# Attention over graph blocks: two chunks at a time, some products on GpSimd, and stage weights loaded ahead

## What was changed

In attention a unit is two chunks (13 units a group, the last of one chunk). ScalarE still makes one exponential a chunk and slope, into a slot of a unit; there are two such slots. VectorE takes the maximum of the two exponentials for a unit, in place. The product with the counts is made by GpSimd for units 2, 4, 6 and 8 (as a minimum and a multiplication), by VectorE for the others; the products have three slots of a unit. The running maxima of the next group are spread over the first 7 units, after the product of their unit (for unit 0 before it); 7 of those of group 1 are made ahead of group 0. The limits are spread by matmuls with a broadcast column as the stationary operand and the identity as the moving one, in place of diagonal matrices that VectorE made; turn, limits and rows come after units 7, 8 and 9. Groups are unrolled. The first group's counts and the masks of group 1 are loaded in the projection stage. The weights of the aggregations are loaded in the stage before the first of them, or in the split ahead of GIN's, and those of all three projections in the second aggregation, where VectorE folds them too, after the first five blocks.

```diff
-    AHEAD = 19
-    E_SLOTS, P_SLOTS = 2, 3
+    UNITS = (NB + 1) // 2
+    AHEAD, LEAD, P_SLOTS = 7, 7, 3
+    POOLS = (2, 4, 6, 8)
...
+        def made(g, u):
+
+            n = sum((v in POOLS) == (u in POOLS) for v in range(u + 1))
+            return (s_pool, g * len(POOLS) + n) if u in POOLS else (s_p, g * (UNITS - len(POOLS)) + n)
...
+        def maxima(g, u):
+
+            first = LEAD if g == 0 else 0
+            left = NB - first
+            return range(first + left * u // AHEAD, first + left * (u + 1) // AHEAD) if u < AHEAD else ()
...
+            @block.gpsimd
+            def _(pool):
+                def body(g, first, last):
+                    for u in POOLS:
+                        done = g * UNITS + u
+                        for c in unit(u):
+                            pool.wait_ge(s_cnt[c // GB], g * 16 + 16)
+                        if done >= P_SLOTS:
+                            pool.wait_ge(s_pv, done - P_SLOTS + 1)
+                        pool.wait_ge(s_x, done + 1)
+                        x = e[:, at_unit(g, u), 0]
+                        pool.tensor_scalar(x, x, 1.0, None, ALU.min)
+                        pool.drain()
+                        pool.tensor_tensor(p[:, done % P_SLOTS], of_unit(x, u), counts_of(u), ALU.mult).then_inc(s_pool, 1)
...
                     for c in range(NB):
+                        u = c // 2
+                        if c % 2 == 0 and g * UNITS + u >= 2:
+                            act.wait_ge(*(made(g, u - 2) if u >= 2 else made(g - 1, UNITS + u - 2)))
...
                 def body(g, first, last):
+                    for u in range(UNITS):
+                        many = len(unit(u))
+                        done = g * UNITS + u
+                        dve.wait_ge(s_e, g * NB + (unit(u)[-1] + 1))
+                        m = at_unit(g, u)
+                        x = e[:, m, 0, 0:many * GW]
+                        dve.tensor_tensor(x, x, e[:, m, 1, 0:many * GW], ALU.max).then_inc(s_x, 1)
+                        if not last and u == 0:
+                            for n in maxima(g, u):
                                 greatest(g + 1, n)
...
+                        if u == 1 and not first:
                             take(g - 1)
+                        if u not in POOLS:
+                            if done >= P_SLOTS:
+                                dve.wait_ge(s_pv, done - P_SLOTS + 1)
+                            dve.wait_ge(s_x, done + 1)
+                            dve.scalar_tensor_tensor(p[:, done % P_SLOTS, :, 0:many * P], of_unit(e[:, m, 0], u), 1.0, counts_of(u),
+                                                     ALU.min, ALU.mult).then_inc(s_p, 1)
+                        if 1 <= u <= 3 and not first:
+                            for j in range(2 * u - 2, min(2 * u, GB)):
+                                settle(g - 1, j)
+                        if not last and u > 0:
+                            for n in maxima(g, u):
+                                greatest(g + 1, n)
...
+                for n in range(LEAD):
+                    greatest(1, n)
...
                 def rows(g):
+                    pe.wait_ge(s_rcol, g + 1)
                     for r in range(2):
                         many, one = spread(r)
-                        pe.matmul(many, ones[:], diag[:, r, 0:4, :], start=True, stop=True, skip_group_check=True)
-                        mm = pe.matmul(one, ones[:], diag[:, r, 4, :], start=True, stop=True, skip_group_check=True)
+                        for j in range(GB):
+                            mm = pe.matmul(many[:, j, :] if j < 4 else one, rcol[:, r, j:j + 1].to_broadcast([P, P]), k.ident[0:P, 0:P],
+                                           start=True, stop=True, skip_group_check=True)
...
+            owns = [Own(nc, gcn, f"g{n}", ins[f"W{n}T"], ins[f"L0_gnn_b{n}"]) for n in (1, 2, 3)]
+            stage_first_split(nc, k, ring, pa, owns)
+            stage_aggregate(nc, k, "g1", ring, False, pa, "gcn", owns[0], out_parts=pb)
+            stage_aggregate(nc, k, "g2", ring, False, pb, "gcn", owns[1], out_parts=pa, then=[p1, p3, p4])
+            stage_aggregate(nc, k, "g3", ring, True, pa, "last", owns[2])
```

More of the change, by code:

```diff
@@ L506, in _ @@
                     ring.load(sp, k, i, i)
+                for own in owns:
+                    own.load(sp)
             @block.scalar
@@ L556, in load, with __init__ @@
         sp.dma_start(self.tile[:, i, :], src).then_inc(self.loaded[i], 16)
+class Own:
+    def __init__(self, nc, ctx, name, w, bias, rb1=None, eps=None):
+        sb, sem = sb_of(nc, ctx), sem_of(nc, ctx)
+        self.wt = sb(f"{name}_w", [128, 2, D], F32)
+        self.brow = sb(f"{name}_bias", [P, D], F32)
+        self.src = [w.rearrange("(h p) n -> p h n", h=2), row_bcast(bias, P, D)]
+        self.into = [self.wt, self.brow]
+        if rb1 is not None:
+            self.rb1row = sb(f"{name}_rb1", [P, D], F32)
+            self.eps1 = sb(f"{name}_eps", [P, 1], F32)
+            self.src += [row_bcast(rb1, P, D), row_bcast(eps, P, 1)]
+            self.into += [self.rb1row, self.eps1]
+        self.many = len(self.src)
+        self.s_w = sem(f"{name}_own")
+    def load(self, sp):
+        for tile, src in zip(self.into, self.src):
+            sp.dma_start(tile[:], src).then_inc(self.s_w, 16)
@@ new lines, with __init__, scratch, load @@
+class Projection:
+    def __init__(self, nc, ctx, name, w, bias, wq, wk, bq=None, bk=None):
+        self.name, self.w, self.bias, self.wq, self.wk, self.bq, self.bk = name, w, bias, wq, wk, bq, bk
+        sb = sb_of(nc, ctx)
+        self.wt = sb(f"{name}_w", [128, 2, D + 2], F32)
+        self.base = sb(f"{name}_base", [P, 2], F32)
+        if bias is not None:
+            self.brow = sb(f"{name}_bias", [P, D], F32)
+            self.bqk = sb(f"{name}_bqk", [P, 2], F32)
+        self.loads = 3 + 3 * (bias is not None)
+    def scratch(self, nc, ctx):
+        sb = sb_of(nc, ctx)
+        self.wqk = sb(f"{self.name}_wqk", [128, 2, D], F32)
+        self.prod = sb(f"{self.name}_prod", [128, 2, 2, D], F32)
+        self.s_w = sem_of(nc, ctx)(f"{self.name}_pw")
+    def load(self, sp):
+        sp.dma_start(self.wt[:, :, 0:D], self.w.rearrange("(h p) n -> p h n", h=2)).then_inc(self.s_w, 16)
+        sp.dma_start(self.wqk[:, 0, :], row_bcast(self.wq, 128, D)).then_inc(self.s_w, 16)
+        sp.dma_start(self.wqk[:, 1, :], row_bcast(self.wk, 128, D)).then_inc(self.s_w, 16)
+        if self.bias is not None:
+            sp.dma_start(self.brow[:], row_bcast(self.bias, P, D)).then_inc(self.s_w, 16)
+            sp.dma_start(self.bqk[:, 0:1], row_bcast(self.bq, P, 1)).then_inc(self.s_w, 16)
+            sp.dma_start(self.bqk[:, 1:2], row_bcast(self.bk, P, 1)).then_inc(self.s_w, 16)
+    def fold(self, dve):
+        wt, wqk, prod, base = self.wt, self.wqk, self.prod, self.base
+        dve.wait_ge(self.s_w, 16 * self.loads)
+        for v in range(2):
+            for h in range(2):
+                dve.tensor_tensor(prod[:, v, h, :], wt[:, h, 0:D], wqk[:, v, :], ALU.mult)
+        dve.drain()
+        for v in range(2):
+            dve.tensor_reduce(wt[:, :, D + v], prod[:, v], AX.X, ALU.add)
+        if self.bias is None:
+            dve.memset(base[:], 0.0)
+        else:
+            dve.drain()
+            for v in range(2):
+                dve.tensor_tensor(prod[0:P, v, 0, :], self.brow[:], wqk[0:P, v, :], ALU.mult)
+            dve.drain()
+            dve.tensor_reduce(base[:], prod[0:P, :, 0, :], AX.X, ALU.add)
+            dve.drain()
+            dve.tensor_tensor(base[:], base[:], self.bqk[:], ALU.add)
+        dve.drain()
@@ L576, in __init__, with stage_aggregate @@
         self.s_hi, self.s_lo, self.s_cols = sem("mw_hi"), sem("mw_lo"), sem("mw_cols")
-def stage_aggregate(nc, k, name, ring, last_pass, parts, finish, w, bias, out_parts=None, rb1=None, eps=None, mw=None):
+def stage_aggregate(nc, k, name, ring, last_pass, parts, finish, own, out_parts=None, mw=None, then=()):
     gin = finish == "gin"
@@ L592, in stage_aggregate @@
         ring.passes += 1
-        wt = sb("w", [128, 2, D], F32)
-        brow = sb("bias", [P, D], F32)
+        wt, brow, s_w, nw = own.wt, own.brow, own.s_w, own.many
+        for projection in then:
+            projection.scratch(nc, ctx)
         z_lo = sb("z_lo", [P, GB, D], F32)
@@ L616, in _ @@
             def _(sp):
[L617 to L621, removed]
+                for projection in then:
+                    projection.load(sp)
                 if gin:
@@ L766, in _ @@
                         low_weights(i)
+                for projection in then:
+                    projection.fold(dve)
                 with dve.Fori(1, NG) as it:
@@ L801, in __init__ @@
         self.s_max = sem_of(nc, ctx)(f"{name}_max")
+        self.counts = sb_of(nc, ctx)(f"{name}_counts", [128, GB, N], F16)
+        self.s_cnt = [sem_of(nc, ctx)(f"{name}_cnt{n}") for n in range(NG)]
 def piece(dram, g, n):
@@ L834, in _ @@
```

(151 more changed lines are left out.)

53 lines of the change are left out of this document (19 added, 34 removed).

## The computation

```python
h = x @ Wv + bv
q = h @ wq + bq
k = h @ wk + bk
e = q[src] + k[dst]
c = jnp.where(e > 0, e, NEG_SLOPE * e)
m = jax.ops.segment_max(c, dst, num_segments=n)
ex = jnp.exp(c - m[dst])
s = jax.ops.segment_sum(ex, dst, num_segments=n)
attn = ex / s[dst]
out = jax.ops.segment_sum(h[src] * attn[:, None], dst, num_segments=n)
```

## Baseline

| | |
|---|---|
| median of three runs | 3477.24 us |
| the profiled execution, its span | 3476.9 us, 3475.2 us |
| TensorE (PE) busy | 3016.4 us, 87% |
| VectorE (DVE) busy | 2525.6 us, 73% |
| ScalarE (ACT) busy | 1374.4 us, 40% |
| GpSimd (POOL) busy | 72.3 us, 2% |
| attention matmuls (L1267), all three stages | 858.3 us busy, 101.0 us idle before them |
| x (L1212), p (L1224), running maxima (L1150) on VectorE | 301.2, 302.1 and 249.5 us, 803, 806 and 866 ns each |
| one exponential of a chunk (L1121, L1123) on ScalarE | 816 and 802 ns |

### One profiled run, no edit

One profiled execution on the slowest core, in us unless ns is written; L12 is line 12 of the kernel. 1 busy time (PEld: TensorE's weight loads), 2 busy tenths in 40 slices (PEclk: granted clock), 3 DMA queues, 4 the chain that ended last, 5 costly groups with the idle time before them and its releaser, 6 DMA issues. The chain is left out here.

```text
span 3475.2 us, 70545 instructions
## 1 busy us (share of the span) xinstructions
PE 3016.4 (87%) x23266; PEld 2387.2 (69%) x23267; DVE 2525.6 (73%) x4932; ACT 1374.4 (40%) x2721; POOL 72.3 (2%) x91
## 2 busy tenths in 40 slices
PE   3999999999959999977889697999995899878885
PEld 3999998888836565645767465676663677656664
DVE  4999999999922222248998444777776899679995
ACT  1333333333310000015556212666664566545553
POOL 0000000000000000000000000100000000000000
PEclk9999999999979999988999898999997899989997
DMA  1112222232333333324331452100001542144311
GB/s 60 35 45 72 72 72 91 91 103 97 106 135 120 108 119 114 120 72 157 121 101 37 135 166 79 19 0 0 0 0 55 184 123 90 48 144 128 112 55 37
DMA packets 188113, 297.63 MB, mean 86 GB/s; under 512 B 27024, under 2 KB 166535, under 8 KB 188040
## 3 DMA queue, kind: packets, MB, share of 16 engines
q1 hardware_dynamic: 179640, 253.53, 23.7%
q0 software_dynamic: 8400, 43.21, 3.3%
HBM read 248.73 MB, written 47.96 MB: 85 GB/s over the span
## 5 line engine op out<-in xcount | busy, mean ns | idle before, releaser
L1267 PE MATMUL ps<-h_att,t_p 125*125 125x257 f32 x3750 | 858.3, 387 | 101.0 <-DVE t_p L1224 82.0
L1267 PEld LDWEIGHTS ps<-h_att,t_p 125*125 125x125 f32 x3750 | 687.6, 189 | 263.9 <-DVE t_p L1224 144.3
L445 PE MATMUL ps<-dst_hot,src_hot 125*128 125x125 f16 x11150 | 653.4, 218 | 1.0
L445 PEld LDWEIGHTS ps<-dst_hot,src_hot 125*128 125x128 f16 x11150 | 633.5, 97 | 15.6 <-DVE src_hot L335 12.5
L335 DVE TENSOR_SCALAR src_hot<-src_iota,src_f 125x3200 f16<-125x3200 f16 x446 | 466.8, 1047 | 0.0
L1121 ACT ACTIVATE t_e<-t_rrow,q 125x625 f32<-125x625 f32 x375 | 306.0, 816 | 345.7 <-DVE t_x L1212 338.6
L385 ACT ACTIVATE r_hi<-ps 125x512 f16<-125x512 f32 x223 | 134.7, 604 | 532.2 <-PE ps L427 532.2
L1224 DVE SCALAR_TENSOR_TENSOR t_p<-t_x,t_counts 125x625 f32<-125x625 f32 x375 | 302.1, 806 | 37.9 <-PE ps L1267 26.2
L1212 DVE TENSOR_TENSOR t_x<-t_e 125x625 f32<-125x625 f32 x375 | 301.2, 803 | 37.3 <-ACT t_e L1123 33.3
L660 PE MATMUL ps<-parts_a,a_ring 125*125 125x512 f16 x1250 | 282.6, 383 | 47.9 <-DMA g_bias<-in_L_gnn_b 47.9
L1123 ACT ACTIVATE t_e<-t_rrow,q_slope 125x625 f32<-125x625 f32 x375 | 300.6, 802 | 0.0
(11 more groups left out here) (237 smaller groups left out, 4042.6 us busy)
## 6 DMA issues: line engine op xcount, KB each, us to landing
a_ring<-a_dram SPq DMA_DIRECT2D x100, 781.2 KB, 4.4
m_masks<-m_dram SPq DMA_DIRECT2D x75, 781.2 KB, 6.2
t_counts<-a_dram SPq DMA_DIRECT2D x75, 781.2 KB, 4.6
ea<-in_eaT SPq DMA_DIRECT2D x224, 125.0 KB, 2.1
a_dram<-a_out POOLq DMA_DIRECT2D x25, 781.2 KB, 4.0
m_dram<-m_out POOLq DMA_DIRECT2D x25, 781.2 KB, 3.7
gi_staged<-in_L_gnn_w SPq DMA_DIRECT2D x10, 512.0 KB, 6.2
xs<-in_x SPq DMA_DIRECT2D x1, 3125.0 KB
```

The source lines that it names most:

```text
L445: mm = pe.matmul(chunk(c), src_hot[:, i, c, :], dst_hot[:, i, :], start=False, stop=False, skip_group_check=True)
L1267: mm = pe.matmul(k.ps[0:P, j, 0:D + 1], p[:, p_slot(c), j, :], k.h[:, c, :], start=(c == 0), stop=(c == NB - 1))
```

## Expected

The prediction took middle attention groups to be bound by VectorE and last groups by TensorE. From 3477 us, edges gave -26 and nine middle groups +18, making 3469 us, range 3425 to 3512.

## Timing with the edit

Run time went up by 5.2%.

The changed kernel takes 3657.52 us (median of four runs, 3656.98 to 3658.20) against 3477.72 us for the kernel before in the same comparison (3476.72 to 3480.61): a ratio of 1.0515, 95% interval 1.0502 to 1.0527, some 180 us slower. The profiled execution of the changed kernel has a span of 3656.3 us, at a mean granted clock of 0.934 against 0.957 before.

A forecast was written before the change was run, and what follows sets the result against it.

The forecast's parts named there:

- GpSimd takes products off VectorE: Attention: joining chunks and giving GpSimd four products takes some 12 us a group off VectorE, a gain in the sum only.
- From the end of a group to the product of unit 6: Middle attention groups: closing, products, maxima, then GpSimd take 34 us, against 27 that TensorE needs for the units before.
- TensorE's idle time in that stretch: Middle attention groups, up to product 6: TensorE still idles about 7 us, about as now.
- GpSimd's time for a unit: Attention units given to GpSimd: multiplication 2.4 us, with the minimum ahead of it 4.2 us.
- The way to a slower end: Attention: GpSimd needs 6 us a unit, or longer pauses cost TensorE its clock; about 3497 us; slower had chance 0.32.
- Maxima packed into the first seven units: Middle attention groups: all 25 maxima back to back cost +1 to +3 us a group, nine groups about +18.
- The edges between stages: Edges: three projections save about 23 us, four aggregations 2 to 3 each, less a folding pause of 6; net -26.
- the 7 to 10 that were to remain: Ahead of each of three projections: TensorE's wait, 15.23 us at the third, shrinks to some 7 to 10 us.

## Review

### Why the prediction was wrong

The main cause of the 180 us: GpSimd and VectorE did not work at the same time on what the attention needs. While GpSimd ran its minimum or its multiplication, a VectorE instruction with two inputs in SBUF stood still, and the other way round. With GpSimd's four products a group put back on VectorE, and all the rest of the change kept, the kernel took 3482.65 us in place of 3657.52. With all products on VectorE and GpSimd doing the same two instructions on tiles of its own, for which nobody waited, it took 3716.58 us: the work alone, without any wait for its result, costs 234 us.

- "GpSimd takes products off VectorE": the forecast counted about 12 us of relief a group and VectorE's remaining instructions at their lengths alone, so it put the price of their overlap with GpSimd at nothing. This is the step that failed. The relief itself was sized about right (11 us a group: 5.8 of products given away, 3.6 by joined chunks, 1.5 by the diagonal matrices that are gone). VectorE got rid of 87 us of products in the three attentions and its other instructions became 215 us longer; the running maximum went from 866 to 1382 ns in the mean, because the 63 of 288 that started beside GpSimd took 2982 to 3461 ns. From the end of a group to the product of unit 6 the forecast counted 34 us; a middle group of the second attention took 46.4, and 35.2 with GpSimd's products put back on VectorE. TensorE's idle time in that stretch was 15.5 us, where about 7 had been forecast. An instruction with one input, bn_stats, kept 421 ns against 424 before, beside an addition with two inputs that went from 418 to 779 ns. The Trainium skill's page "SBUF — State Buffer", section "Who interferes with whom", states this: a VectorE instruction with two SBUF inputs and a GpSimd instruction that reads SBUF share a read port, and the second to start waits for the whole of the first. The trace agrees, by a 0.42 us addition that took 2.68 us and ended 0.1 us before GpSimd's instruction.
- GpSimd's time for a unit: 4.2 us had been taken, from an operation of 3125 elements with two inputs. The multiplication fitted that operation (2.4 us forecast, median 2.49), the minimum did not: 3588 ns in the mean, where 1.8 had been allowed. The unit needs 6.2 us. This error alone is not the 180 us, but much of the size hangs on it: with the minimum left out and the multiplication kept on GpSimd, the kernel took 3504.44 us, since VectorE then loses 89 us and is rid of 88.
- The way to a slower end was named (GpSimd at 6 us a unit, or pauses that cost TensorE its clock) and priced at 3497 us. Both came true, and the price was far too low. GpSimd's part by itself, the changed kernel against the one with the products put back, adds 105 us of idle time before the attention matmuls (142.0 to 247.4) and 61 us to their busy time (864.3 to 925.3), the latter with the granted clock in the attentions down from 0.95 or 0.96 to 0.89 or 0.90. It had been priced by middle groups only; a last group, with no maxima, took 68.5 us too in place of 54.5.
- Maxima packed into the first seven units were to cost middle groups 1 to 3 us each, +18 us in all: the direction held, the size did not. Without GpSimd's products the attentions took 1057.9 us in place of 1013.1, +45; a middle group of the second one took 69.8 us in place of 65.4, +4.4. The pauses lie where the maxima are packed, but which part of the new arrangement makes them was read from the trace, not tested.
- The edges between stages: -26 forecast, -32 measured (2462.1 to 2430.3 us outside the attentions). TensorE's wait ahead of the third projection went from 15.23 to 4.66 us, as forecast in kind, and somewhat better than the 7 to 10 that were to remain.

What stays open: in the changed kernel the holding up of VectorE and the wait for GpSimd's product, in which ScalarE has no slot, are interwoven; the runs show that the first is enough for a loss of this size, not what the second adds.

### What to carry to other kernels

Before work of VectorE is given to GpSimd, look at how many inputs VectorE's other instructions in that stretch have in SBUF. Here most have two: the engines took turns, and VectorE gained the work given away less the time that it stood still beside GpSimd. The 87 us given away cost it 215 us, and its balance was even (the kernel still 22 us slower) when GpSimd's part was one instruction of about 2.7 us in place of two of 6.2. One input is no guarantee: with GpSimd on tiles of its own, a one-input multiplication of 25 elements a partition on VectorE took 1120 ns in place of 180 beside GpSimd's fill of a tile (1141 ns).

The run without GpSimd's products suggests one more thing, which was not tested by itself: work taken off a bound engine in sum can be worth nothing if what remains is packed into the stretch in which it is bound. VectorE was busy 28 us less than before there (2497.8 in place of 2525.6 us), and the attentions took 45 us more.

### What the runs showed of the hardware

The wait goes both ways and lasts for the instruction: a VectorE product that takes 1.46 us alone took 4.22 us beside GpSimd's minimum, and GpSimd's multiplication behind it 3.19 us in place of 2.49. In the changed kernel GpSimd's minimum took 3362 to 3365 ns in the 22 cases in which no VectorE instruction was running when it started, and 3791 to 3817 ns in the 30 in which a running maximum had 0.56 to 0.60 us to go. Beside a bn_stats, which has one input, it took 3362 ns.

A short VectorE instruction waits as well: with GpSimd on tiles of its own, an addition of five elements a partition, 0.17 us alone, had a median of 1.59 us.

On GpSimd an instruction with one input was slower than one with two: the in-place minimum of 125 x 1250 f32 values took at least 3362 ns, the multiplication of as many f32 values by f16 counts 2487 ns. The Trainium skill's "GPSIMD Engine Reference", section "Engine selection", has it the other way round, one-input operations at roughly line rate and two-input ones about twice as slow as on VectorE. For the second the trace comes near (2.49 against 1.46 us, 1.7 times); for the first it differs, and the measurement decides. Why the minimum is slow, no run shows.
